# Which engine issues the weight loads of the tile steps

### What does this kernel compute?

```python
def _moe_level(x, Wr, W1, b1, W2, b2, k):
    probs = softmax(einsum('bsd,de->bse', x, Wr))
    _, top_idx = top_k(probs, k)
    dispatch = one_hot(top_idx, ...).sum(axis=-2)
    xm = x[:, :, None, :] * dispatch[..., None]
    h = relu(einsum('bsed,edf->bsef', xm, W1) + b1)
    y = einsum('bsef,efd->bsed', h, W2) + b2
    return sum(y * probs[..., None], axis=2)

x = x + gnn(layernorm(x), adj, W, b)          # x: 2048 x 256, adj: 2048 x 2048
x = x + level1(level0(layernorm(x)))          # 4 experts, then 8
```

### What was edited?

The loads of the tile steps (level 1's weights) are issued by GpSimd, at the head of its own step, and no longer by SP ahead of the row load. They get their own pair of semaphores, since the loads of the graph stage stay with SP.

```diff
+        w_fetched = [sem(f"w_fetched{m}") for m in range(2)]
...
 def w_load(sp, n, l, e, s, ms=BOTH):
...
-                    sp.dma_start(stage[:, 0, :]..., W1v[l][at(e, 1)]...).then_inc(w_loaded[0], 16)
+                    sp.dma_start(stage[:, 0, :]..., W1v[l][at(e, 1)]...).then_inc((w_fetched if l else w_loaded)[0], 16)
...
-                    sp.dma_start(stage[:, 1, :]..., W2v[l][at(e, 1)]...).then_inc(w_loaded[1], 16)
+                    sp.dma_start(stage[:, 1, :]..., W2v[l][at(e, 1)]...).then_inc((w_fetched if l else w_loaded)[1], 16)
...
 def w_square(act, n, l, e, s, ms=BOTH):
...
-                act.wait_ge(w_loaded[m], 16 * n + 16)
+                if l:
+                    act.wait_ge(w_fetched[m], 16 * (n - EXPERTS[0]) + 16)
+                else:
+                    act.wait_ge(w_loaded[m], 16 * n + 16)
...
 # SP, tiles(l)
                 def step(t, h, turn, ended):
-                    if turn:
-                        w_load(sp, *turn_tiles(turn[0]), ms=(turn[1],))
                     if not (isinstance(t, int) and t in (0, TILES[l] - 1)):
                         tile_load(sp, l, t + 1, 1 - h)
...
 # GpSimd, tiles(l)
                 def step(t, h, turn, ended):
+                    if turn:
+                        w_load(pool, *turn_tiles(turn[0]), ms=(turn[1],))
```

More of the change, by code:

```diff
@@ L307, in w_load @@
                 if m == 0:
-                    sp.dma_start(stage[:, 0, :].rearrange("p (k f) -> p k f", k=KD), W1v[l][at(e, 1)].rearrange("e p k f -> (e p) k f")).then_inc(w_loaded[0], 16)
+                    sp.dma_start(stage[:, 0, :].rearrange("p (k f) -> p k f", k=KD), W1v[l][at(e, 1)].rearrange("e p k f -> (e p) k f")).then_inc((w_fetched if l else w_loaded)[0], 16)
                 else:
-                    sp.dma_start(stage[:, 1, :].rearrange("p (c d) -> p c d", c=FC), W2v[l][at(e, 1)].rearrange("e p c d -> (e p) c d")).then_inc(w_loaded[1], 16)
+                    sp.dma_start(stage[:, 1, :].rearrange("p (c d) -> p c d", c=FC), W2v[l][at(e, 1)].rearrange("e p c d -> (e p) c d")).then_inc((w_fetched if l else w_loaded)[1], 16)
         def w_square(act, n, l, e, s, ms=BOTH):
```

### What did one profiled run look like?

The page is one execution under the profiler, slowest core; times in us unless marked ns, Lnnn a source line. Parts: engine busy times, 40 slices in busy tenths (PEclk is TensorE's granted clock), DMA queues, the critical chain, the costliest instruction groups (busy, mean ns, idle before and its releaser), DMA issues. The chain is left out here.

```text
span 808.5 us, 19709 instructions
## 1 busy us (share of the span) xinstructions
PE 654.1 (81%) x5550; PEld 547.8 (68%) x5551; DVE 479.8 (59%) x1327; ACT 415.8 (51%) x724; POOL 274.0 (34%) x431
## 2 busy tenths in 40 slices
PE   5667599889428899999999598158889999999941
PEld 3555498768317788888888354137678888888830
DVE  4788846566673777775554378726754444444418
ACT  6789613343416988885443032138855544555500
POOL 5566323456551132332222025702332222222220
PEclk9899899889659999999999668568999999999975
DMA  8776052463434465542220512444522222211436
GB/s 285 226 252 242 19 171 92 125 190 130 140 111 133 113 149 139 156 105 54 53 53 25 210 43 79 143 141 131 134 52 47 48 48 52 52 43 48 144 112 228
DMA packets 97802, 95.30 MB, mean 118 GB/s; under 512 B 59137, under 2 KB 83394, under 8 KB 95490
## 3 DMA queue, kind: packets, MB, share of 16 engines
q1 hardware_dynamic: 87922, 71.25, 31.4%
q0 software_dynamic: 7392, 20.23, 7.4%
q10 hardware_dynamic: 2416, 2.91, 1.2%
HBM read 58.66 MB, written 27.31 MB: 106 GB/s over the span
## 5 line engine op out<-in xcount | busy, mean ns | idle before, releaser
L1104 ACT ACTIVATE U<-Z,tprm 128x256 f32<-128x256 f32 (+1 forms) x352 | 167.9, 528 | 178.1 <-PE Z L1514 103.0
L1512 PE MATMUL Z<-xT,R 128*128 128x256 f16 (+1 forms) x704 | 182.8, 263 | 14.1 <-issue 9.2
L1514 PE MATMUL Z<-xT,R 128*128 128x256 f16 (+1 forms) x704 | 182.9, 263 | 0.0
L1513 PE MATMUL Z<-xT,R 128*128 128x256 f16 (+1 forms) x704 | 182.1, 262 | 0.0
L1296 DVE TENSOR_TENSOR rows<-U 128x512 f16<-128x512 f32 (+1 forms) x176 | 108.8, 618 | 111.9 <-ACT U L1110 108.9
L986 POOL DMA_INDIRECT ys<-yout,yid x76 | 73.9, 972 | 292.6 <-DVE yout L1270 266.1
L1526 PE MATMUL Y<-R,U 128*128 x608 | 167.3, 275 | 2.4 <-DVE yout L1270 2.3
L1527 PE MATMUL Y<-R,U 128*128 x608 | 167.2, 275 | 0.0
L1528 PE MATMUL Y<-R,rows 128*128 x608 | 167.0, 275 | 0.0
L1512 PEld LDWEIGHTS Z<-xT,R 128*128 x704 | 71.4, 101 | 30.1 <-issue 20.7
L1431 PE MATMUL Y<-U,R 128*128 128x256 f16 x256 | 74.1, 289 | 3.8 <-DVE U L1212 3.8
(11 more groups left out here) (258 smaller groups left out, 1054.7 us busy)
## 6 DMA issues: line engine op xcount, KB each, us to landing
stage<-in_L_ffn_W_dram SPq DMA_DIRECT2D x24, 1024.0 KB, 5.5
stage<-in_adj_dram SPq DMA_DIRECT2D x8, 1024.0 KB, 6.2
U<-in_adj_dram SPq DMA_DIRECT2D x8, 1024.0 KB, 5.4
R<-ys SPq DMA_DIRECT2D x16, 512.0 KB, 7.4
yout<-in_x_dram SPq DMA_DIRECT2D x18, 128.0 KB, 2.1
x_dram<-yout SPq DMA_DIRECT2D x16, 128.0 KB, 3.1
pad_rows<-zeros SPq DMA_DIRECT2D x8, 256.0 KB, 5.2
R<-x_dram SPq DMA_DIRECT2D x1, 2048.0 KB, 10.3
```

The lines of the kernel that those rows point to most:

```text
L1104: act.activation(hid[:, c, 0:w], Z[:, c, 0:w], ACT.Relu, bias=tprm[:, h, 2 + c:3 + c], scale=tprm[:, h, 0:1]).then_inc(hid_made, 1)
L1512: pe.matmul(z, hi, xT[:, h, k, wide], start=(k == 0), stop=False)
L1513: pe.matmul(z, hi, xT[:, h, KD + k, wide], start=False, stop=False)
L1514: ins = pe.matmul(z, lo, xT[:, h, k, wide], start=False, stop=(k == KD - 1))
```

### How fast was the old version?

| what | value |
| --- | --- |
| median of 3 runs | 810.75 us (810.18 to 811.63) |
| the profiled execution's own time | 810.29 us |
| its span in the trace | 808.5 us |
| TensorE matmul busy | 654.1 us, 81% of the span |
| VectorE busy | 479.8 us, 59% |
| ScalarE busy | 415.8 us, 51% |
| GpSimd busy | 274.0 us, 34% |
| SP's and the other hardware queue q1 | 71.25 MB, 31.4% of 16 DMA engines |
| GpSimd's software queue q0 | 20.23 MB, 7.4% |

### What was predicted before the run?

TensorE was taken to set the pace in the tile steps, weight loads mattering only if their ScalarE square comes late. The sum 6 + 2 - 3 - 1.5 gave some 3.5 us slower: 814 us, range 807.5 to 822.

### Faster or slower?

New time over old: 1.0028, so close to no change.

| | before | changed |
| --- | --- | --- |
| median of 11 runs each | 811.63 us (807.75 to 812.93) | 814.23 us (812.10 to 817.86) |
| profiled execution, its own time | 810.29 us | 813.17 us |
| its span in the trace | 808.5 us | 811.5 us |

The ratio is 1.0028, with a 95% interval of 1.0015 to 1.0042: the change costs about 2.3 us.

The account below looks back on a forecast made before the run.

Parts of the forecast that it names:

- The direction: Whole kernel: slower by some 3.5 us; chances faster 0.2, the same 0.2, slower 0.6.
- Level 0's term: Ten loads in level 0's steps: squares 1.5 to 3 us late, 0 to 1.5 us a load, about 6 us.
- the way to a faster kernel: Cheap descriptors, quick landing, every square within ScalarE's slack; only level 1's head and freed rows count: 807 us; faster 0.2.
- The last four loads of level 1: Last four weight loads in level 1's tile steps: their squares come late, costing about 2 us.
- The head of level 1: Start of level 1: GpSimd issues the first load some 3 us earlier than SP; about 3 us come back.
- The freed rows: SP's row loads no longer queue behind weights: perhaps 1 to 2 us gained, 1.5 in the sum.

### Why was the prediction right, and where it was wrong?

**The main cause.** The change moved the ten loads of level 0 and the last four of level 1 behind the sends of results in GpSimd's own order of work, some 2 to 10 us later than SP had issued them (5.7 us for a load in the middle of level 0, at 307.88 instead of 300.54 with 1.6 us of that shared by all work around it). In the trace ten of these fourteen loads' squares on ScalarE then waited for their weights, where none had waited before, and the two stretches with these loads took 4.3 us more; the two loads at the head of level 1, which GpSimd could issue earlier than SP, gave 2.8 us back. A kernel in which SP issued these fourteen loads just as late, on the hardware queue, took 819.06 us beside 813.39 us, a ratio of 1.0071 (1.0050 to 1.0092); of its 5.8 us its trace shows 4.1 us in these two stretches and 1.3 us between the levels, for which no cause was found. A kernel in which GpSimd issued all sixteen, but ahead of its sends, took 810.55 us beside the same 813.39, a ratio of 0.9963 (0.9949 to 0.9978). So the place in the order makes the loss, and the engine doesn't. GpSimd's transfers did take longer, 5.9 to 6.3 us from issue to landing beside SP's 5.5 us, but that decides nothing where the load has some 10 us. The Trainium skill's page "DMA: Bandwidth & Descriptors" says under "Issuing engine by pattern" that the hardware path is generally the faster one; by that difference in landing, the traces agree.

**The total.** Forecast were 814 us, 3.5 us more than before; measured were 814.23 us and a ratio of 1.0028 (1.0015 to 1.0042), some 2.3 us more. The direction was right, and so was the mechanism: later loads behind the sends cost time, and an earlier load at the head of level 1 gives some back. That the two times nearly agree owes something to chance: the kernel before had 810.75 us in its first three runs and 811.63 us over eleven, and two errors in the sum partly offset each other: level 0's loads cost some 4 us less than forecast, and the row loads, counted at 1.5 us, gave nothing.

**Level 0's term was mis-sized.** About 6 us were forecast for its ten loads; the trace shows 1.9 us. Two things were taken too dear. The descriptors of a second-layer load, 1024 pieces, were put at 2 to 3 us, an estimate from a send of 128 rows (0.97 us). They held GpSimd 0.94 us, and those of a first-layer load, 256 pieces, 0.75 us. The Trainium skill's page "SBUF — State Buffer" warns, in its box on VectorE blocking a GpSimd transfer, that descriptors can't be written while VectorE holds a shared port; the sixteen issues took 0.73 to 0.78 us and 0.91 to 0.96 us without an outlier, so no run here shows that for these loads. And the squares were put at 1.5 to 3 us late, every load to cost whatever ScalarE's slack behind the square didn't cover, 0 to 1.5 us. By the landings in the trace of the changed kernel seven of the ten squares wait for their weights, 5.3 us in all and 1.57 us at most, and ScalarE's idle time behind the square, up to 1.43 us, swallows most of that. The start of the tiles' results slips by 0.34, 0.44 and 1.03 us in three steps and by less than 0.1 us in each of the others. So what the forecast named as the way to a faster kernel, cheap descriptors and squares that fit into the slack, came true for most of level 0. (The time for that outcome was put at 807 us. By the forecast's own terms, 3 and 1.5 us off 810.75, it comes to 806.3 us, and both lie below its range of 807.5 to 822.)

**The last four loads of level 1 were sized right.** About 2 us were forecast, 2.35 us are in the trace. With SP issuing just as late it was 2.39 us.

**The head of level 1 was right.** The forecast was that GpSimd issues the first load some 3 us earlier than SP, which had two row loads and the bias loads in front of it, and that 3 us come back. The trace shows 2.84 us. With these two loads alone on GpSimd the kernel took 810.18 us beside 813.39, a ratio of 0.9968 (0.9953 to 0.9982), which is 2.6 us.

**The freed rows gave nothing.** The forecast counted 1 to 2 us for row loads that no longer queue behind 1 MB of weights. With all sixteen loads off SP's queue and issued in time, level 0's tiles took 0.03 us more than before. The step that failed is that TensorE waits for those rows at all. By the times of the semaphores in the trace of before, every row transfer with a weight load in front of it on SP's queue had landed at least 1.2 us before TensorE first used its rows. In the changed kernel that became at least 5.1 us, and rows that are early already save nothing by coming earlier. TensorE's two longest pauses before a tile's first layer in the early steps of level 1 are 2.25 and 2.18 us in the trace of before, and 2.23 and 2.19 us in that of the changed kernel. What these pauses are made of wasn't tested. At the head of level 1 the rows even lose: the transfer for its second tile landed 2.7 us after its issue before, and 5.5 us after it in the changed kernel, where the weights are under way at the same time. In the kernel with only the head's two loads on GpSimd TensorE then waited 1.84 us for these rows, where it had waited 1.30 us for ScalarE before, so they now limit what the head can gain.

So the sum was 6 + 2 - 3 - 1.5 in the forecast and is 1.9 + 2.35 - 2.84 by the trace, 1.4 us, 1.7 us with 0.3 us that lie between the levels; the timed 2.3 us has that within its interval (1.2 to 3.4 us).

### What carries over to other kernels?

A transfer is issued in the order of work of the engine that issues it, so ask what stands in front of it there, and when that is done; the last wait in front of it is its real time of issue. Compare the room between issue and first use with the time to landing: here 10.8 us were ample for 5.5 us, and 6.1 us were too few for 5.9 us and what the engine needs to start. If one engine's queue has better gaps in one stage and worse ones in another, move only the transfers that gain: the two loads at the head of level 1 alone gave 2.6 us, and the other fourteen took back more than that. Or look for an earlier place in the same queue: with all sixteen loads on GpSimd ahead of its sends the ratio was 0.9963.

### What did the hardware show that was not expected?

The software queue moved the weights in fewer packets than the hardware queue. The page of the changed kernel, DMA totals and queues: packets, MB, share of the 16 engines' span.

```profile
DMA packets 91658, 95.30 MB, mean 117 GB/s; under 512 B 59137, under 2 KB 75202, under 8 KB 89346
...
q1 hardware_dynamic: 77426, 54.47, 24.6%
q0 software_dynamic: 11744, 37.01, 13.5%
```

Before there were 97802 packets, 83394 of them under 2 KB; q1 had 87922 and q0 7392. The sixteen loads thus were 10496 packets on q1 (87922 - 77426), 656 a load, and are 4352 on q0 (11744 - 7392), 272 a load. Exactly 8192 packets under 2 KB have gone: the 1024 pieces of 1 KB in each of the eight second-layer loads. In the packets of the trace those of 4 KB on q0 rise from 2880 to 6976, which is 256 for each of the sixteen loads, and those of 1 KB on q1 fall by 8192. So GpSimd's queue moved the second-layer weights, 1024 pieces of 1 KB, in 256 packets of 4 KB. What joins the pieces no run here shows. The landing didn't gain by it: 5.9 us beside 5.5 us.
